# A two-pass pair kernel: product of the gates taken from copied projections in the first pass, logits scaled on ScalarE in the second

## Chip, cores and metric

The kernel runs on one core of a Trainium2 chip. The metric is the device time of one execution in microseconds (us). All data are float32.

## What is computed

The reference is a layer of two halves, each added to its input. x has the shape 1 x 512 x 512 x 128 (i, j and 128 channels). `_ln_c` and `_ln_t` normalize over the channels. In its essentials:

```python
# first half, on xn = _ln_c(x)
a = sigmoid((xn @ Wa1 + ba1) * (xn @ Wa2 + ba2))      # 16 channels
b = sigmoid((xn @ Wb1 + bb1) * (xn @ Wb2 + bb2))      # 16 channels
g = sigmoid(xn @ Wg + bg)                             # 128 channels
z = einsum('bikc,bkjc->bijc', a, b)
x = x + g * (_ln(z, ln2_g, ln2_b) @ Wz + bz)

# second half, on t = tokens of x, tn = _ln_t(t)
logits = einsum('bsd,ed->bse', tn, gate_w) + gate_b   # 64 experts
probs = softmax(logits, axis=1)                       # over the tokens
vals, idx = top_k(probs, 8)                           # 8 tokens for each expert
...                                                   # two small products for the chosen tokens
t = t + scatter of the results
```

## The kernel before

Positions are worked on in groups: 128 rows i by 8 columns j (GT = 8), that is 128 partitions by 8 tiles of 128 channels, 512 KB. There are 256 groups. The engines run two passes over them, each with its own order of instructions that is written out by hand; semaphores tie the engines together. Pages and diffs name VectorE DVE or `V`, ScalarE ACT or `A`, TensorE PE, GpSimd POOL or `G`, and SyncE SP.

**First pass** (`body1` of each engine, 16 groups u to a round). SP loads x of group n (L405). VectorE takes the statistics of its eight tiles (L855), and for each pair of groups runs a chain of small operations on 128x16 numbers, `norm_op`, that makes scale and shift: four operations of `spread_op`, nine of `root_op` (a reciprocal square root from an integer seed), and three for the shift, 16 in all, spread between the statistics. The last one (L825) lets GpSimd normalize seven tiles (L518); the eighth is VectorE's own (L904). TensorE transposes the tiles (L1306) in halves of four and, in the same half, multiplies those of the group before with all weights (L1309): 64 columns of projections and 128 of the gate, into PSUM banks 2 and 3 for the first half and 4 and 5 for the second. ScalarE then does, for each half, the sigmoid of the gate (L652), the copy of the first projections out of PSUM (L655, 128x128), and the copy of the next transposed half (L660). VectorE multiplies the second projections, still in PSUM, with that copy (`product`, L849, one for each half). TensorE may write the banks of a half again after that product (`prod_ready`, L1303). ScalarE takes the sigmoid of the product for a group two back (L668) into `ba_all`. a is also transposed (L1324), copied out by VectorE (L916) and stored; the gate is stored to memory.

**Second pass** (`body2`, eight groups u to a round). z is built slab by slab (L1338), moved and centred by VectorE (`take_z`, L932), squared by ScalarE (L686), summed by GpSimd, and normalized and transposed for later groups (L1344). Products of z with `w_z` (L1351) stand in PSUM; VectorE multiplies them with the gate in two halves (L999), GpSimd adds x (L584, L586), SP stores the result, and VectorE takes its statistics (L1029). TensorE's order in one step n is: transposes of y of group n-1 (L1372), logits of group n-2 (L1379), z with w_z of group n+1 (L1351), in even steps a product for z (L1338), in every fourth the turning of zn (L1344), and last the transposes of the scaled logits of group n-3 (L1408), which wait for `logit_ready` and `exp_done`. ScalarE's order in one step is: the copy of y of group n-1 (L711), which waits until the logits of n-2 are done, since they read the same buffer, then the negated maximum (L716) and the exponential (L720) of group n-4. VectorE's order is: both gatings, the maximum of n-4 (L1007), the scaling of the logits of n-3 (L1016, 128x512 by a root for each tile), the index of the maximum (L1021), `take_z` in odd steps, then the statistics with the chain of the pair before between them (`root2_op`, 13 operations, in even steps; the last three follow each other).

A tail gathers the best tokens of each expert and runs the two small products.

Of the kernel before, what the change touches and what calls it, by code (L numbers as in the profile page):

```python
# [13 lines left out]
P = 128  # L14
# [11 lines left out]
SEED_GAIN = 0.703952253  # L26
SEED_STEP = 2.38924456
STEP_GAIN = 0.375 * SEED_GAIN
ROOT_UNIT = 1.0 / (ROOT_CZ * STEP_GAIN) ** 2
UNIT = 1.0 / STEP_GAIN ** 2  # L30

# [10 lines left out]
CH1 = 15  # L42
CH2 = 13
CH3 = 13
# [8 lines left out]
def build(nc, x, Wa1, ba1, Wa2, ba2, Wb1, bb1, Wb2, bb2, ln2_g, ln2_b, Wg, bg, Wz, bz,  # L53
# [25 lines left out]
    gate_dram = nc.dram_tensor("gate_dram", (NG, P, GT, CZ), F32, kind="Internal").ap()  # L79
    cand_dram = nc.dram_tensor("cand_dram", (P, NCH, K + 1), F32, kind="Internal").ap()  # L80
# [4 lines left out]
    with ctx:  # L85
# [12 lines left out]
        w_z = sb("w_z", [P, HT, CZ])  # L98
# [3 lines left out]
        ARENA = 14928  # L102
# [17 lines left out]
        p1 = carve(2, HT, 2 * C)  # L120
        prod = carve(2, GT, 2 * C)
        at_out = carve(HT, P)
        st1 = carve(2, 2 * GT, 6)
        tmp1 = carve(5, 2 * GT)
# [14 lines left out]
        z_mask = carve(HT)  # L139
        assert top[0] <= g_at + 4 * GT * CZ  # L140
# [18 lines left out]
        tmp2 = carve(4, 2 * GT)  # L159
        yroot = carve(2, 2 * GT)  # L160
# [66 lines left out]
        weights_ready = sem("weights_ready")  # L227

# [156 lines left out]
        def _(sp):  # L385
# [105 lines left out]
        def _(pool):  # L491
# [17 lines left out]
            def body1(r):  # L509
                for u in range(U1):  # L510
# [6 lines left out]
                    for t in range(GT - 1):  # L517
                        norm = G.tensor_scalar(x_in[:, s, t], x_in[:, s, t], norm1[:, par, 0, i + t:i + t + 1],  # L518
                                               norm1[:, par, 1, i + t:i + t + 1], ALU.mult, ALU.add)
# [111 lines left out]
        def _(act):  # L631
            A = nc.scalar

            for j in range(GT):
                act.dma_start(wz_raw[j * C:(j + 1) * C, :], Wz).then_inc(weights_in, 16)
                act.dma_start(ln2_col[j * C:(j + 1) * C, 0:1], ln2_g.unsqueeze(1)).then_inc(weights_in, 16)
                act.dma_start(ln2_col[j * C:(j + 1) * C, 1:2], ln2_b.unsqueeze(1)).then_inc(weights_in, 16)


            def body1(r):  # L640
                for u in range(U1):
                    n = r * U1 + u
                    for half in range(2):
                        m, v = n - 1, (u - 1) % U1
                        if valid(m):
                            banks = psum[:, 2 + 2 * half:4 + 2 * half, 0:2 * (4 * C + CZ)].rearrange(
                                "p b (t c) -> p b t c", t=2)
                            act.wait_ge(proj_ready, 2 * m + half + 1)
                            if half == 0:
# [4 lines left out]
                            since(act, prod_ready, 2 * (m - 1) + half + 1)  # L654
                            A.activation(p1[:, half].rearrange("p (b t) c -> p b t c", b=2),  # L655
                                         banks[:, :, :, 0:2 * C], ACT.Copy).then_inc(p1_ready, 1)
                        if valid(n):
                            act.wait_ge(xt_psum, 2 * n + half + 1)
                            since(act, proj_ready, 2 * (n - 1) + half + 1)
                            A.activation(xT1[:, half], psum[:, half, :], ACT.Copy).then_inc(xt_ready, 1)  # L660
# [833 lines left out]
```

## Time and profile before

| | us |
|---|---|
| time, median of 3 runs (lowest to highest) | 3085.29 (3081.78 to 3092.1) |
| the profiled execution's own time | 3084.8 |
| its span, first to last instruction | 3083.1 |
| VectorE busy in the span | 2589.4 (84%) |
| TensorE busy (matmuls) | 2505.4 (81%) |
| GpSimd busy | 1748.8 (57%) |
| ScalarE busy | 1354.6 (44%) |

The profile is one execution. Shares over the whole span are means over two passes with different orders, so they are read by stretch. PEld is TensorE's loading of weights, which overlaps its matmuls. A row of the timeline starts with its start and its length; several instructions of one kind can be merged (x4). "idle before" is the time for which the engine stood still before the row, with the line that ended it. Neighbouring instructions of one engine overlap, so the distance from start to start is shorter than the length.

### The profile page before, as it was taken

The numbers are of one execution on the slowest core, as the hardware profiler recorded it, in microseconds if no ns is written. First come the engines' busy times: TensorE is split into PE (matmuls) and PEld (weight loads), VectorE is DVE, ScalarE is ACT, GpSimd is POOL, SyncE is SP. The second block draws the span as 40 slices with busy tenths as digits, with TensorE's granted clock in tenths as the row PEclk, the third lists the DMA queues.
The fourth block names the chain that finished last, engine by engine and source line by source line (L and its number), as shares of the span: only waits on it lengthen the run. The fifth ranks groups of instructions, "written<-read, shape, count | busy, mean of one in ns | idle before, by whom it ended". The sixth has DMA issues, their size and how long they took to land. (4 is left out here: it accounts for less than half of the span.)

```text
span 3083.1 us, 75376 instructions
## 1 busy us (share of the span) xinstructions
PE 2505.4 (81%) x16595; PEld 2079.9 (67%) x16595; DVE 2589.4 (84%) x10539; ACT 1354.6 (44%) x3008; POOL 1748.8 (57%) x2714
## 2 busy tenths in 40 slices
PE   5888888888888886788988888888888888877726
PEld 4777777777777775576776767667767666756514
DVE  6888888888888882699999998898999999998951
ACT  3766666666666663233333333333333333333310
POOL 4766666666666663565555555555555555544420
PEclk9999999999999998899999999999999989898957
DMA  4888888878887774687887877777777767788806
GB/s 157 256 253 247 254 248 247 253 248 251 247 250 251 250 243 148 204 280 257 272 279 255 278 270 247 242 255 260 267 257 270 264 237 269 258 289 319 319 31 222
DMA packets 276120, 763.25 MB, mean 248 GB/s; under 512 B 45563, under 2 KB 78781, under 8 KB 275645
## 3 DMA queue, kind: packets, MB, share of 16 engines
q1 hardware_dynamic: 246844, 739.94, 72.3%
q10 hardware_dynamic: 28416, 19.09, 2.1%
q8 instruction: 104, 1.70, 0.2%
q14 instruction: 244, 1.99, 0.2%
q0 software_dynamic: 512, 0.53, 0.1%
HBM read 471.74 MB, written 287.70 MB: 246 GB/s over the span
## 5 line engine op out<-in xcount | busy, mean ns | idle before, releaser
L518 POOL TENSOR_SCALAR arena<-arena 128x128 f32<-128x128 f32 x1792 | 776.3, 449 | 391.5 <-DVE arena L825 391.5
L1309 PE MATMUL psum<-w_all,arena 128*128 128x192 f32 x4096 | 913.4, 328 | 0.1
L1306 PE MATMUL psum<-ident,arena 128*128 128x128 f32 x2048 | 566.9, 277 | 180.5 <-DVE arena L849 159.9
L584 POOL TENSOR_TENSOR arena<-arena 128x512 f32<-128x512 f32 x256 | 324.3, 1267 | 679.0 <-DVE arena L999 450.3
L1309 PEld LDWEIGHTS psum<-w_all,arena 128*128 128x128 f32 x4096 | 627.8, 194 | 36.2 <-ACT arena L660 0.4
L711 ACT ACTIVATE arena<-psum 128x1024 f32<-128x1024 f32 x256 | 261.9, 1023 | 885.6 <-PE psum L1379 876.5
L855 DVE BATCH_NORM_STATS2 arena<-arena 128x6 f32<-128x128 f32 x2048 | 532.8, 282 | 1.7
L1029 DVE BATCH_NORM_STATS2 arena<-arena 128x6 f32<-128x128 f32 x2048 | 505.2, 282 | 11.2 <-POOL arena L586 8.9
L1379 PE MATMUL psum<-w_exp,arena 128*128 128x64 f32 x4096 | 510.0, 280 | 0.0
L1379 PEld LDWEIGHTS psum<-w_exp,arena 128*128 128x128 f32 x4096 | 504.9, 201 | 0.0
L652 ACT ACTIVATE arena<-psum 128x512 f32<-128x512 f32 x512 | 305.8, 597 | 357.5 <-PE psum L1309 351.9
L1306 PEld LDWEIGHTS psum<-ident,arena 128*128 128x128 f32 x2048 | 288.1, 141 | 253.8 <-issue 181.0
L1351 PE MATMUL psum<-w_z,arena 64*128 64x512 f32 x1024 | 307.0, 678 | 64.4 <-DVE arena L999 62.8
L999 DVE TENSOR_TENSOR arena<-psum,arena 128x512 f32<-128x512 f32 x512 | 328.0, 683 | 30.5 <-issue 17.1
L586 POOL TENSOR_TENSOR arena<-arena 128x512 f32<-128x512 f32 x256 | 324.0, 1266 | 0.0
L660 ACT ACTIVATE arena<-psum 128x512 f32<-128x512 f32 x512 | 310.2, 606 | 23.7 <-PE psum L1306 23.7
L1408 PE MATMUL psum<-ident,arena 128*128 128x128 f32 x1024 | 171.7, 294 | 155.1 <-ACT psum L720 155.0
L1372 PE MATMUL psum<-ident,arena 128*128 128x128 f32 x2048 | 293.7, 291 | 1.2 <-POOL arena L586 1.2
L1338 PEld LDWEIGHTS psum<-b_flat,arena 128*128 128x128 f32 x1024 | 193.2, 199 | 149.8 <-issue 116.6
L1408 PEld LDWEIGHTS psum<-ident,arena 128*128 128x128 f32 x1024 | 125.6, 150 | 248.8 <-issue 238.3
L1338 PE MATMUL psum<-b_flat,arena 128*128 (+1 forms) x1024 | 266.6, 406 | 31.8 <-DMA arena<-aT_dram 26.0
L1372 PEld LDWEIGHTS psum<-ident,arena 128*128 128x128 f32 x2048 | 256.1, 152 | 4.8 <-POOL arena L586 2.3
(187 smaller groups left out, 3123.2 us busy)
## 6 DMA issues: line engine op xcount, KB each, us to landing
arena<-in_x_dram SPq DMA_DIRECT2D x512, 512.0 KB, 4.5
gate_dram<-arena SPq DMA_DIRECT2D x256, 512.0 KB, 4.8
arena<-gate_dram SPq DMA_DIRECT2D x256, 512.0 KB, 5.8
out_dram<-arena SPq DMA_DIRECT2D x256, 512.0 KB, 3.1
arena<-aT_dram SPq DMA_DIRECT2D x128, 256.0 KB, 5.2
aT_dram<-arena SPq DMA_DIRECT2D x64, 256.0 KB, 3.1
b_flat<-in_L_ffn_weight_dram ACTq DMA_DIRECT2D x64, 256.0 KB, 5.5
b_flat<-in_L_ffn_weight_dram SPq DMA_DIRECT2D x32, 512.0 KB, 11.3
```

The source lines that it names most:

```text
L518: norm = G.tensor_scalar(x_in[:, s, t], x_in[:, s, t], norm1[:, par, 0, i + t:i + t + 1], norm1[:, par, 1, i + t:i + t + 1], ALU.mult, ALU ...
L584: G.tensor_tensor(yg[:, s, 0:HT], yg[:, s, 0:HT], xg[:, s, 0:HT], ALU.add)
L586: G.tensor_tensor(yg[:, s, HT:GT], yg[:, s, HT:GT], xg[:, s, HT:GT], ALU.add).then_inc(y_ready, 1)
L660: A.activation(xT1[:, half], psum[:, half, :], ACT.Copy).then_inc(xt_ready, 1)
L855: last = V.bn_stats(st1[:, u // 2 % 2, u % 2 * GT + t], x_in[:, u % NX1, t])
L999: V.tensor_tensor(tiles, psum[:, half, :], tiles, ALU.mult).then_inc(done, 1)
L1029: last = V.bn_stats(st2[:, u // 2 % 2, u % 2 * GT + t], yg[:, u % NX, t])
L1306: xt = PE.transpose(psum[:, half, t * P:(t + 1) * P], x_in[:, u % NX1, half * HT + t], ident[:, :])
L1309: pr = PE.matmul(psum[:, 2 + 2 * half + t // 2, at:at + 4 * C + CZ], xT1[:, half, t * P:(t + 1) * P], w_all[:, :], start=True, stop=True)
L1338: last = PE.matmul(psum[:, bank, 0:SLAB], at_in[:, slot, k], ba_all[:, k, c, z_cols(slab)], start=(k == 0), stop=(k == KB - 1))
L1372: last = PE.transpose(psum[:, 2 + t // HT, t % HT * P:(t % HT + 1) * P], yg[:, v % NX, t], ident[:, :])
L1379: last = PE.matmul(psum[:, 4 + v % 2, t * E:(t + 1) * E], yT[:, t * P:(t + 1) * P], w_exp[:, :], start=True, stop=True)
```

## The change

In the first pass ScalarE copies all 64 projection columns (`proj`, 128x256 for a half) and the copy, not the product, frees the PSUM banks (`p1_ready` in TensorE's wait). The product becomes one operation for a whole group, on two operands in SBUF, half a group later in VectorE's order, and its result is written so that the sigmoid reads it in order. It also waits for the sigmoid of the group before (`ab_ready`), as there is one buffer for it now. The normalization becomes (x - mean) * scale; the added 1 moves into ScalarE's copy of the transposed tiles. The root has eight operations with two quadratic factors instead of nine, so the chain of the first pass has 13 operations, all in even steps, and that of the second pass and of z has 12.

In the second pass the scaling of the logits moves to ScalarE, as eight copies of 128x64 with a scale read from SBUF for each tile, between the copy of y and the negated maximum. In even steps the first two operations of the chain stand between the two gatings, its last one stands in the following odd step, and `take_z` moves to the end of the even step. `w_z` is parked in memory during the first pass, to make room.

```diff
-CH1 = 15
-CH2 = 13
-CH3 = 13
+CH1 = 12
+CH2 = 12
+CH3 = 12
...
+            sp.dma_start(w_z, w_z_dram).then_inc(w_z_back, 16)
...
+            act.wait_ge(weights_ready, 1)
+            act.dma_start(w_z_dram, w_z_made).then_inc(w_z_parked, 16)
...
                             A.activation(g_out[:, v % 4, half * HT:(half + 1) * HT].rearrange("p (b t) c -> p b t c", b=2),
                                          banks[:, :, :, 4 * C:], ACT.Sigmoid).then_inc(g_ready, 1)
-                            since(act, prod_ready, 2 * (m - 1) + half + 1)
-                            A.activation(p1[:, half].rearrange("p (b t) c -> p b t c", b=2),
-                                         banks[:, :, :, 0:2 * C], ACT.Copy).then_inc(p1_ready, 1)
+                            if half == 0:
+                                since(act, prod_ready, m - 1)
+                            A.activation(proj[:, v % 2, half * HT:(half + 1) * HT].rearrange("p (b t) c -> p b t c", b=2),
+                                         banks[:, :, :, 0:4 * C], ACT.Copy).then_inc(p1_ready, 1)
...
-                        act.wait_ge(prod_ready, 2 * m + 2)
+                        act.wait_ge(prod_ready, m + 1)
...
                         A.activation(ba_all[:, bass.ds(blk, 2), :, bass.ds(g * GT, GT)],
-                                     prod[:, v % 2].rearrange("p t (w c) -> p w c t", w=2), ACT.Sigmoid).then_inc(ab_ready, 1)
+                                     prod.rearrange("p (w c) t -> p w c t", w=2), ACT.Sigmoid).then_inc(ab_ready, 1)
...
+                    k, w = n - 3, (u - 3) % U2
+                    if valid(k):
+                        act.wait_ge(l_psum, k + 1)
+                        since(act, lt_psum, k)
+                        act.sem_inc(act_gate, 1)
+                        act.wait_ge(chain2, (r * (U2 // 2) + (u - 3) // 2 + 1) * CH2)
+                        act.sem_inc(act_gate, 1)
+                        for t in range(GT):
+                            at = w % 2 * GT + t
+                            last = A.activation(logit[:, t], psum[:, 4 + w % 2, t * E:(t + 1) * E], ACT.Copy,
+                                                scale=yroot[:, w // 2 % 2, at:at + 1])
+                        last.then_inc(logit_ready, 1)
...
-                    def product(m, v, half):
+                    def product(m, v):
                         if valid(m):
-                            dve.wait_ge(p1_ready, 2 * m + half + 1)
-                            since(dve, ab_ready, m - 1)
+                            dve.wait_ge(p1_ready, 2 * m + 2)
+                            since(dve, ab_ready, m)
                             dve.sem_inc(dve_gate, 1)
-                            banks = psum[:, 2 + 2 * half:4 + 2 * half, 0:2 * (4 * C + CZ)].rearrange(
-                                "p b (t c) -> p b t c", t=2)
-                            V.tensor_tensor(prod[:, v % 2, half * HT:(half + 1) * HT].rearrange("p (b t) c -> p b t c", b=2),
-                                            banks[:, :, :, 2 * C:4 * C],
-                                            p1[:, half].rearrange("p (b t) c -> p b t c", b=2), ALU.mult).then_inc(prod_ready, 1)
+                            V.tensor_tensor(prod.rearrange("p w t -> p t w"), proj[:, v % 2, :, 2 * C:4 * C],
+                                            proj[:, v % 2, :, 0:2 * C], ALU.mult).then_inc(prod_ready, 1)
...
-                    product(n - 7, u - 7, 1)
...
-                    product(n - 6, u - 6, 0)
+                    product(n - 7, u - 7)
...
-                        for half, done in enumerate((gated_low, gated)):
-                            tiles = yg[:, s, half * HT:(half + 1) * HT].rearrange("p t c -> p (t c)")
-                            V.tensor_tensor(tiles, psum[:, half, :], tiles, ALU.mult).then_inc(done, 1)
+                        tiles = yg[:, s, 0:HT].rearrange("p t c -> p (t c)")
+                        V.tensor_tensor(tiles, psum[:, 0, :], tiles, ALU.mult).then_inc(gated_low, 1)
+                    if chains:
+                        dve.wait_ge(ybn_done, 2 * p + 2)
+                        dve.sem_inc(dve_gate, 1)
+                        chain(0, 1)
+                    chain_last()
+                    if valid(n):
+                        tiles = yg[:, s, HT:GT].rearrange("p t c -> p (t c)")
+                        V.tensor_tensor(tiles, psum[:, 1, :], tiles, ALU.mult).then_inc(gated, 1)
...
-                        V.tensor_tensor(logit, psum[:, 4 + w % 2, :].rearrange("p (t e) -> p t e", e=E),
-                                        root.unsqueeze(2).to_broadcast([P, GT, E]), ALU.mult).then_inc(logit_ready, 1)
...
-                    step = z_step(r, h, rr, u - 1) if u % 2 == 1 else None
-                    if step:
-                        take_z(*step, 7)
...
+                    step = z_step(r, h, rr, u) if u % 2 == 0 and bn else None
+                    if step:
+                        take_z(*step, 7)
                     chain(10)
-                    chain(11)
-                    chain(12)
...
                         if projects:
-                            since(pe, prod_ready, 2 * (m - 1) + half + 1)
+                            since(pe, p1_ready, 2 * (m - 1) + half + 1)
```

## Rows read from the trace of the kernel before

**Rows 1.** Busy time by stretch: start:end, length, engines, granted clock, DMA share, GB/s.

```profile
44.90:1180.00 1135.10, 967.60 (x6352) 857.00 (x6352) 963.75 (x4831) 777.59 (x1787) 766.46 (x1771) 1.00 0.80 247
...
1263.00:2700.00 1437.00, 1245.47 (x8076) 998.24 (x8076) 1331.49 (x4668) 482.38 (x1025) 810.98 (x762) 0.94 0.77 262
2700.00:2928.00 228.00, 170.66 (x1180) 135.66 (x1180) 208.39 (x745) 72.70 (x152) 107.45 (x88) 0.94 0.87 313
```

**Rows 2.** Instruction groups, 1263 to 2700: busy us, mean ns | idle before, releasers.

```profile
L999 DVE TENSOR_TENSOR arena<-psum,arena 128x512 f32<-128x512 f32 x440 | 281.9, 683 | 24.6 <-issue 13.7 <-PE psum L1351 5.5
```

**Rows 3.** Waits, 100 to 1150: total us, times, longest.

```profile
PE psum L1306 <- DVE arena L849: 150.0, 230, 1.7
...
DVE arena L849 <- ACT arena L655: 107.0, 118, 2.9
```

**Rows 4.** Timeline of VectorE in one pair of the first pass: start, length.

```profile
705.80 0.18 DVE L825 TENSOR_SCALAR arena<-arena 128x16 f32<-128x16 f32 x1
...
708.31 0.29 DVE L849 TENSOR_TENSOR arena<-psum,arena 128x128 f32<-128x128 f32 x1 [0.73 <-ACT arena L655]
...
713.38 0.69 DVE L916 COPY arena<-psum 128x512 f32<-128x512 f32 x1
713.98 0.28 DVE L849 TENSOR_TENSOR arena<-psum,arena 128x128 f32<-128x128 f32 x1
...
714.82 0.17 DVE L825 TENSOR_SCALAR arena<-arena 128x16 f32<-128x16 f32 x1
```

**Rows 5.** Timeline of VectorE and ScalarE near the end of the first pass.

```profile
1168.35 0.29 DVE L849 TENSOR_TENSOR arena<-psum,arena 128x128 f32<-128x128 f32 x1 [1.62 <-ACT arena L655]
...
1171.41 0.27 ACT L655 ACTIVATE arena<-psum 128x128 f32<-128x128 f32 x1
1171.57 0.61 ACT L660 ACTIVATE arena<-psum 128x512 f32<-128x512 f32 x1
...
1171.86 0.29 DVE L849 TENSOR_TENSOR arena<-psum,arena 128x128 f32<-128x128 f32 x1 [1.56 <-ACT arena L655]
```

**Rows 6.** Timeline of TensorE in the second pass, after idle times of several lengths.

```profile
2075.98 1.52 PE L1351 MATMUL psum<-w_z,arena 64*128 64x512 f32 x4 [2.30 <-DVE arena L999]
...
2085.42 2.00 PE L1338 MATMUL psum<-b_flat,arena 128*128 128x256 f32 x8
...
2830.66 0.84 PE L1408 MATMUL psum<-ident,arena 128*128 128x128 f32 x4 [1.72 <-ACT psum L720]
...
2832.99 2.55 PE L1379 MATMUL psum<-w_exp,arena 128*128 128x64 f32 x16
...
2881.33 0.63 PE L1408 MATMUL psum<-ident,arena 128*128 128x128 f32 x4 [1.72 <-ACT psum L720]
```

**Rows 7.** The page's costliest groups: GpSimd's normalization.

```profile
L518 POOL TENSOR_SCALAR arena<-arena 128x128 f32<-128x128 f32 x1792 | 776.3, 449 | 391.5 <-DVE arena L825 391.5
```

**Rows 8.** Timeline of TensorE and ScalarE in one step of the last slab.

```profile
2858.81 1.28 PE L1379 MATMUL psum<-w_exp,arena 128*128 128x64 f32 x10
2860.02 1.13 PE L1351 MATMUL psum<-w_z,arena 64*128 64x512 f32 x4
2860.20 1.02 ACT L711 ACTIVATE arena<-psum 128x1024 f32<-128x1024 f32 x1 [3.48 <-PE psum L1379]
...
2861.45 0.66 ACT L720 ACTIVATE psum<-psum,arena 128x512 f32<-128x512 f32 x1
...
2862.03 0.19 ACT L720 ACTIVATION_READ_ACCUMULATOR psum<-psum,arena 128x1 f32 x1
...
2862.37 0.63 PE L1408 MATMUL psum<-ident,arena 128*128 128x128 f32 x4 [1.22 <-ACT psum L720]
...
2863.71 1.90 PE L1379 MATMUL psum<-w_exp,arena 128*128 128x64 f32 x16
```

**Rows 9.** ScalarE's groups in the tail, without and with a pointer operand (L743).

```profile
L743 ACT ACTIVATE arena<-arena 64x8 f32<-64x8 f32 x1 | 0.3, 287 | 0.0
L742 ACT ACTIVATE arena<-arena 64x2 f32<-64x2 f32 x1 | 0.2, 204 | 16.7 <-DVEq L1178 16.7
```

More of the change, by code:

```diff
@@ L25 @@
 SEED = 0x5F1FFFF9
[L26 to L30, printed above, removed]
+ROOT_GAIN = 0.76283453
+ROOT_A = (-2.0 * 1.68908173, 1.68908173 ** 2 + 0.69757253 ** 2)
+ROOT_B = (-2.0 * 0.35966216, 0.35966216 ** 2 + 0.97660152 ** 2)
+ROOT_UNIT = 1.0 / (ROOT_CZ * ROOT_GAIN) ** 2
+UNIT = 1.0 / ROOT_GAIN ** 2
 GT = 8
@@ L97, in build @@
         w_exp = sb("w_exp", [P, E])
-        w_z = sb("w_z", [P, HT, CZ])
         gate_b_col = sb("gate_b_col", [P, 1])
-        ARENA = 14928
+        ARENA = 15424
         arena = sb("arena", [P, ARENA])
@@ L159, in build @@
         tmp2 = carve(4, 2 * GT)
+        w_z = carve(HT, CZ)
         yroot = carve(2, 2 * GT)
@@ L648, in body1 @@
                             act.wait_ge(proj_ready, 2 * m + half + 1)
+                            if isinstance(m, int) and m == 0 and half == 0:
+                                act.wait_ge(w_z_parked, 16)
                             if half == 0:
@@ L768, in _, with root_op @@
             for j in range(HT):
-                V.tensor_scalar(w_z[:, j, :], wz_fold, z_mask[:, j:j + 1], None, ALU.mult)
+                V.tensor_scalar(w_z_made[:, j, :], wz_fold, z_mask[:, j:j + 1], None, ALU.mult)
             V.drain().then_inc(weights_ready, 1)
-            def root_op(i, v, y, t):
+            def root_op(i, v, y, t, q):
                 if i == 0:
@@ L857, in stats @@
                                 last.then_inc(bn_done, 1)
-                    product(n - 7, u - 7, 1)
-                    if chains:
-                        if even:
-                            dve.wait_ge(bn_done, 2 * b + 2)
-                            since(dve, xn_high, 2 * b - 2)
-                            dve.sem_inc(dve_gate, 1)
-                            chain(0, 1)
-                        else:
-                            chain(13)
+                    if chains and even:
+                        dve.wait_ge(bn_done, 2 * b + 2)
+                        since(dve, xn_high, 2 * b - 2)
+                        since(dve, xn_own, 2 * b - 2)
+                        dve.sem_inc(dve_gate, 1)
+                        chain(0, 1)
                     if valid(n):
@@ L872, in body1 @@
                         chain(2, 3)
-                    else:
-                        chain(14)
                     stats(1)
@@ L877, in body1 @@
                         chain(4)
-                    else:
-                        chain(15)
                     stats(2)
@@ L960, in _, with root2_op @@
                 take_z(zi, 1, zi % C, 7 - zi % 2)
-            def root2_op(i, par, base):
+            def root2_op(i, par, base, groups=0):
                 st = st2[:, par]
@@ L967, in root2_op @@
                     dve.sem_inc(dve_gate, 1)
+                if i == 5:
+                    since(dve, logit_ready, groups)
+                    dve.sem_inc(dve_gate, 1)
                 if i < 4:
@@ L984, in chain, with chain_last @@
                             for i in ops:
-                                root2_op(i, cpar, cbase)
+                                root2_op(i, cpar, cbase, 2 * p - 2)
+                    def chain_last():
+                        done = r * (U2 // 2) + (u - 3) // 2
+                        if not even and valid(done, NPAIR):
+                            root2_op(CH2 - 1, (u - 3) // 2 % 2, done * CH2)
                     def finish(*ops):
@@ L1351, in make_h @@
                     last = PE.matmul(psum[:, half, :], znT[rows, u // ZB % 2, u % ZB],
-                                     w_z[rows, :, :].rearrange("p t c -> p (t c)"), start=True, stop=True)
+                                     w_z[rows].rearrange("p t c -> p (t c)"), start=True, stop=True)
                 last.then_inc(h_psum, 1)
```

90 lines of the change are left out of this document (36 added, 54 removed).

## The prediction

> **What bounds the kernel now.** I read the busy time by stretch first, then the waits, then the timeline of one step of each pass. Lengths are us. The profiled execution took 3084.8: a span of 3083.1 and 1.7 around it, 0.5 below the median of 3085.29, so a difference against one holds for the other.
>
> The first pass, from its first product to its last, is the stretch 44.9 to 1180: 1135.1, or 1135.1 / 128 = 8.87 for a pair of groups. No engine fills it: VectorE 85%, TensorE 85%, DMA 0.80 [rows 1]. The second pass has two parts: 1263 to 2700 with 440 gatings, two to a group, hence 220 groups at 6.53 or 110 pairs at 13.06; and 2700 to 2928, the last 36 groups at 6.33, where z is all but done. VectorE is busy for 93% and 91% of them [rows 1, 2].
>
> The waits of the first pass name a lock-step: TensorE's transposes wait 150.0 for VectorE's product (L849), and that product waits 107.0 for ScalarE's copy (L655) [rows 3]. VectorE reads the second projections out of PSUM at two fixed places of its own order; until then TensorE can't reuse the banks, and VectorE in turn stands still until ScalarE has copied the first projections of a late half. In a steady pair of 9.02 (L825 to L825) the reader sees one such idle of 0.73 [rows 4].
>
> **First pass, part by part.** ScalarE now copies both projections, and TensorE waits for that copy alone. TensorE's pace without VectorE in its way is seen at the end of the pass, where only products are left on VectorE: 1168.35 to 1171.86 is 3.51 for a group, 7.0 for a pair, ScalarE's three operations and its sigmoid included [rows 5]. The copy doubles to 256 columns a half. The present one takes 0.27, and the next operation starts 0.16 after it [rows 5], so I put the growth at 0.11 a half (by columns), bounds 0 and 0.27 (a whole second copy). ScalarE, 69% busy [rows 1], has room: 4 x 0.11 = 0.44 a pair. The 256 transposes of a, at the 0.63 / 4 = 0.16 of such a one [rows 6], add 0.3 a pair: TensorE's floor is 7.3.
>
> VectorE: from 9.02 goes the idle of 0.73; three chain operations, 0.17 each [rows 4], partly hidden behind their neighbours, which I take as 0.4 together; and four products of 0.28 become two of 256 columns. The change keeps both inputs of the product in SBUF and writes it with a stride. Its price is between 0.28 (the present half) and 0.69 (L916, 512 columns) [rows 4]; I take 0.45, nearer to the first, since it has half of L916's columns: 4 x 0.28 - 2 x 0.45 = 0.22. That leaves 7.67 in a pair with a copy for a (0.69), and 7.3 in the mean, as half of the pairs have one. Should each product also wait for one of GpSimd's normalizations (0.45 each [rows 7]) and cost 0.69, it is 8.3; with 0.28 and no wait 7.0.
>
> DMA: x and the gate (512 KB each by their shapes) and a's share (64 KB) are 1.114 MB a group. 247 GB/s at a share of 0.80 [rows 1] is 309 GB/s at 1, hence 3.6 a group, 7.2 a pair. GpSimd works 14 x 0.45 = 6.3 a pair [rows 7]; the earlier end of the shorter chain starts it sooner, and it stays below the rest. Subtract-then-multiply in place of multiply-then-add has the same operands and sizes: nothing.
>
> Three resources stand at 7.2 to 7.3 and won't mesh perfectly; I add 0.4 and take 7.7, bounds 7.3 and 8.3: (8.87 - 7.7) x 128 = 150 less, between 73 and 200. What is late next is DMA and TensorE together. The new wait for ab_ready holds VectorE until the sigmoid of the group before is through. Behind it stand the statistics, and GpSimd behind those; but it comes once a group, and its sigmoid ends a whole group earlier in ScalarE's order: nothing.
>
> Parking w_z: one store of 256 KB on ScalarE's queue before any projection is ready, and one load ahead of the second pass on SP's queue, in front of the first loads there: 256 KB at 309 GB/s, at most 1 once. One operation less in the chain of z is visible once, below 1. These cancel.
>
> **Second pass, part by part.** VectorE loses the scaling, one chain operation and the stall at the end of the chain; z's subtraction moves to fill a gap. All of this takes from VectorE, but the time now goes to another loop. From 2858.81 TensorE makes the logits of group n-2 (L1379), ending at 2860.09. ScalarE's copy of the next y (L711), which overwrites their operand, starts at 2860.20; behind it in ScalarE's order come the negated maximum and the exponential (2861.45, its accumulator read ending at 2862.22); TensorE's transpose of the logits (L1408) waits for that until 2862.37; behind it on TensorE stand the transposes of y and the next logits, which end at 2865.61 [rows 8]. From end to end 5.52, all in series: 2.28 from logits to transpose, 3.24 from there. The odd groups of the first part and the last slab run close to this loop already; where z's products are added TensorE needs about 6.
>
> The change puts eight scalings (L1016's work) into ScalarE's order between L711 and the exponential, so all eight lie in this loop. What one costs: the 128-column copy takes 0.27, and the next starts 0.16 after [rows 5]; with 64 columns that is 0.22, and 0.10 to the next. A scale read from SBUF adds the 0.08 by which the operation with a pointer exceeds the one without, 0.287 against 0.204 as read at L743 and L742 [rows 9]: 0.30 in all, and 0.20 to the next with the present overlap of about 0.1. Eight are 1.6. Bounds: 0.8 if the pointer is hidden, 2.4 if nothing overlaps. Nearest is 0.2, because the overlap in the rows is a constant and not a share. The loop becomes 5.52 + 1.6 = 7.12. VectorE, at 13.06 a pair before losing work, isn't the bound any more; its new wait for z at the end of the even groups is covered by that slack. So (14.24 - 13.06) x 110 = 130 and (7.12 - 6.33) x 36 = 28: 158 more.
>
> In its section What ACT_TABLE_LOAD costs, the page ScalarE: Activation LUTs of the Trainium skill gives 186 ns, 0.833 ns a column, 93 ns for each pointer operand and an overlap of 93 ns. For 64 columns that is 0.24 from start to start by estimate, eight in 1.9; the pass would then grow by 235 in place of 158. The rows agree on the pointer (83 ns against 93) and are a little shorter in all.
>
> The clock comes on top. In the loop TensorE has only L1351 (1.13) and, in even groups, z (2.00) to do while ScalarE works; the transpose now comes 3.88 after the logits. Even groups idle for 0.8, odd ones for 2.8, or 2.2 where zn is turned. An idle of 2.30 was followed by the lower level, 1.2 GHz: L1351 took 1.52 in place of 1.13. After an idle of 1.72 I find both: 2.4 GHz at 2881.33, where L1408 takes 0.63, and the lower level at 2830.66, from where to the end of the logits (2835.54) it is 4.88 in place of 3.24 [rows 6]. The extra of 1.64 lies in the loop. I let the clock fall in 6 of 10 of the 110 + 36 groups concerned, more often than not since their idle is longer than 1.72: 146 x 1.64 x 0.6 = 144, bounds 0 and 239.
>
> **The sum.** 3084.8 - 150 + 158 + 144 = 3237.
>
> **The rivals.** A. As above, 3237, by itself 3130 to 3400. For it: the chain in rows 8 has no gap into which the scalings fit.
> B. The same loop, but the clock holds: 3084.8 - 150 + 158 = 3093. For it: an idle of 1.72 did not always bring the clock down. Against: 2.2 and 2.8 are longer.
> C, the other side: the pointer costs nothing from start to start, eight scalings 0.8, loop 6.32. The second pass is then (12.64 - 13.06) x 110 = 46 shorter, with some 60 lost to the clock (idle 2.0 in the odd groups, falls in part), and the first pass's 150 wins: 2949. It decides at eight scalings of 1.0, or 0.13 each, where the loop meets 6.53. For it: the rows show operations overlapping by 0.1, and the fetch of a pointer might do so too. Against: the 0.287 beside 0.204.
> D. The first pass gains only 40, because product and GpSimd block each other or DMA queues up, and the second pass goes as in A: 3084.8 - 40 + 302 = 3347.
>
> **How the numbers follow.** A 0.53, B 0.15, C 0.22, D 0.10. A difference below 0.3% (9) can't be told from no change. Faster: C, a third of B and a little of A make 0.27; same 0.05, slower 0.68. Range 2955 to 3400: half of C and the upper ends of A and D are left out.
>
> **What would show it.** First pass: no wait of TensorE for L849, a pair at 7.7 instead of 8.87, DMA share above 0.9. Second pass: L1408 waiting for the exponential in every group; the eight copies 0.20 apart; ScalarE's L711 to exponential 1.6 longer; VectorE idle, waiting for TensorE; a lower granted clock. I am wrong if the scalings follow each other at 0.11, if VectorE stays above 90% busy in the second pass, or if the first pass stays at 8.5 or more.

## The result and the profile after

The changed kernel takes 3806.54 us (median; 3780.45 to 3814.72) against 3086.93 (3081.78 to 3092.1) for the kernel before, a ratio of 1.2317 (95% interval 1.2253 to 1.238). Its profiled execution took 3805.32, with a span of 3803.6. The prediction was 3237, range 2955 to 3400: slower, as forecast, but by 720 and not by 152, and far outside the range.

Line numbers here are those of each kernel's own file. In the changed one L523 is GpSimd's normalization, L858 the product, L665 the copy of the projections, L678 the sigmoid of the product, L721 the copy of y, L731 the eight scalings, L738 the negated maximum, L742 the exponential, L1305 the transposes of x, L1408 those of the logits, L1372 those of y, L1379 the logits, L1350 the product with `w_z`, and L1337 the one for z.

Busy time by stretch after (columns as in rows 1: PE, PEld, VectorE, ScalarE, GpSimd, clock, DMA share, GB/s):

```profile
49.70:1450.00 1400.30, 1009.40 (x6245) 833.56 (x6244) 920.86 (x4174) 769.63 (x1751) 1400.30 (x1751) 1.00 0.64 198
1556.00:3320.00 1764.00, 1432.36 (x8044) 1131.78 (x8044) 1159.56 (x4307) 826.83 (x2739) 811.38 (x760) 0.84 0.63 212
3320.00:3640.00 320.00, 241.64 (x1189) 190.89 (x1188) 189.57 (x716) 133.88 (x452) 109.40 (x90) 0.68 0.67 227
```

In the first pass one engine is now busy without a gap: GpSimd, 1400.30 of 1400.30, where it had 766 of 1135 [rows 1]. In the second pass VectorE falls from 93% to 66%, only ScalarE has more to do (34% to 47%), and the clock from 0.94 to 0.84, in the last slab to 0.68.

From first to last product the first pass takes 1425 (1135 before); from first to last gating the second takes 2082 (1662 before). So 290 and 420 of the 720 lie in the passes, and 10 around them. Both passes missed: the first was to be 150 shorter, the second 302 longer.

What the first pass waits for, 100 to 1400 (columns as in rows 3), and GpSimd's normalization on the page, the counterpart of rows 7:

```profile
DVE arena L815 <- POOL arena L523: 405.0, 116, 4.5
PE psum L1305 <- POOL arena L523: 362.4, 464, 1.6
```

```profile
L523 POOL TENSOR_SCALAR arena<-arena 128x128 f32<-128x128 f32 x1792 | 1434.8, 816 | 30.6 <-DVE arena L810 30.6
```

The lock-step of rows 3 is gone: nobody waits long for the product any more. Instead VectorE's chain and TensorE's transposes wait for GpSimd, whose normalization takes 816 ns where it took 449 [rows 7]. A pair is 14 normalizations that follow each other at about 0.8, or 11.2, and 1425 / 128 is 11.1.

The serial loop of the second pass, the counterpart of rows 8 (timeline of TensorE and ScalarE, chosen rows of three groups in a row):

```profile
2704.76 1.02 ACT L721 ACTIVATE arena<-psum 128x1024 f32<-128x1024 f32 x1 [4.32 <-PE psum L1379]
2705.69 1.74 ACT L731 ACTIVATE arena<-psum,arena 128x64 f32<-128x64 f32 x8
2707.26 0.26 ACT L738 ACTIVATE arena<-arena 128x1 f32<-128x1 f32 x1
2707.67 0.66 ACT L742 ACTIVATE psum<-psum,arena 128x512 f32<-128x512 f32 x1
...
2708.59 0.63 PE L1408 MATMUL psum<-ident,arena 128*128 128x128 f32 x4 [0.94 <-ACT psum L742]
2709.06 1.04 PE L1372 MATMUL psum<-ident,arena 128*128 128x128 f32 x8
2709.93 1.90 PE L1379 MATMUL psum<-w_exp,arena 128*128 128x64 f32 x16
2711.93 1.02 ACT L721 ACTIVATE arena<-psum 128x1024 f32<-128x1024 f32 x1 [3.48 <-PE psum L1379]
...
2715.74 0.63 PE L1408 MATMUL psum<-ident,arena 128*128 128x128 f32 x4 [2.86 <-ACT psum L742]
2716.32 1.51 PE L1372 MATMUL psum<-ident,arena 128*128 128x128 f32 x8
2717.62 3.51 PE L1379 MATMUL psum<-w_exp,arena 128*128 128x64 f32 x16
2721.06 2.08 PE L1350 MATMUL psum<-arena 64*128 64x512 f32 x4
2723.07 3.78 PE L1337 MATMUL psum<-b_flat,arena 128*128 x8
2726.64 0.82 PE L1408 MATMUL psum<-ident,arena 128*128 128x128 f32 x4
```

From L721 to L721 it is 7.17 (predicted 7.12); the eight scalings take 2707.26 - 2705.69 = 1.57 of it (predicted 1.6). After the odd group's idle of 2.86 the clock falls to the lower of its two levels, 1.2 GHz: the logits take 3.51 instead of 1.90, L1350 2.08 instead of the 1.13 of a full clock [rows 6], z's product 3.78 instead of 2.00 [rows 6]. The next transposes of logits are issued behind that product and come 10.90 after the last ones.

### The profile page after: what moved, and what is told of

It is laid out like the page before. It is cut to its first block and busy times, and to the rows that moved or that the text cites. A ratio compares the mean times of both kernels' runs of the same rounds, so it can differ in the third digit from the quotient of the medians.

```text
span 3803.6 us, 75413 instructions
## 1 busy us (share of the span) xinstructions
PE 2827.6 (74%) x16595; PEld 2264.6 (60%) x16595; DVE 2361.5 (62%) x9507; ACT 1775.1 (47%) x5056; POOL 2410.3 (63%) x2714
## 5 line engine op out<-in xcount | busy, mean ns | idle before, releaser
L523 POOL TENSOR_SCALAR arena<-arena 128x128 f32<-128x128 f32 x1792 | 1434.8, 816 | 30.6 <-DVE arena L810 30.6
L1305 PE MATMUL psum<-ident,arena 128*128 128x128 f32 x2048 | 587.6, 288 | 413.3 <-POOL arena L523 413.2
L721 ACT ACTIVATE arena<-psum 128x1024 f32<-128x1024 f32 x256 | 262.2, 1024 | 1033.5 <-PE psum L1379 1023.7
L1379 PE MATMUL psum<-w_exp,arena 128*128 128x64 f32 x4096 | 621.1, 318 | 0.0
L1379 PEld LDWEIGHTS psum<-w_exp,arena 128*128 128x128 f32 x4096 | 620.4, 239 | 0.0
L1305 PEld LDWEIGHTS psum<-ident,arena 128*128 128x128 f32 x2048 | 287.4, 140 | 556.6 <-POOL arena L523 542.8
L1408 PE MATMUL psum<-ident,arena 128*128 128x128 f32 x1024 | 188.5, 315 | 418.0 <-ACT psum L742 417.1
L1408 PEld LDWEIGHTS psum<-ident,arena 128*128 128x128 f32 x1024 | 135.0, 163 | 539.9 <-issue 533.3
L731 ACT ACTIVATE arena<-psum,arena 128x64 f32<-128x64 f32 x2048 | 446.5, 337 | 2.9 <-issue 1.4
L1350 PE MATMUL psum<-arena 64*128 64x512 f32 x1024 | 360.2, 787 | 4.1 <-DVE arena L1016 3.2
L815 DVE TENSOR_TENSOR arena<-arena 128x16 f32<-128x16 f32 x256 | 85.2, 333 | 443.4 <-POOL arena L523 443.1
L1337 PE MATMUL psum<-b_flat,arena 128*128 (+1 forms) x1024 | 318.9, 465 | 30.4 <-DMA arena<-aT_dram 24.6
L1337 PEld LDWEIGHTS psum<-b_flat,arena 128*128 128x128 f32 x1024 | 225.7, 232 | 193.4 <-issue 152.0
L1372 PE MATMUL psum<-ident,arena 128*128 128x128 f32 x2048 | 329.0, 314 | 0.6 <-POOL arena L591 0.3
## 6 DMA issues: line engine op xcount, KB each, us to landing
b_flat<-in_L_ffn_weight_dram SPq DMA_DIRECT2D x32, 512.0 KB, 11.2
```

The costliest lines, as they stand in the source:

```text
L731: last = A.activation(logit[:, t], psum[:, 4 + w % 2, t * E:(t + 1) * E], ACT.Copy, scale=yroot[:, w // 2 % 2, at:at + 1])
L1305: xt = PE.transpose(psum[:, half, t * P:(t + 1) * P], x_in[:, u % NX1, half * HT + t], ident[:, :])
L1337: last = PE.matmul(psum[:, bank, 0:SLAB], at_in[:, slot, k], ba_all[:, k, c, z_cols(slab)], start=(k == 0), stop=(k == KB - 1))
L1350: last = PE.matmul(psum[:, half, :], znT[rows, u // ZB % 2, u % ZB], w_z[rows].rearrange("p t c -> p (t c)"), start=True, stop=True)
L1372: last = PE.transpose(psum[:, 2 + t // HT, t % HT * P:(t % HT + 1) * P], yg[:, v % NX, t], ident[:, :])
L1379: last = PE.matmul(psum[:, 4 + v % 2, t * E:(t + 1) * E], yT[:, t * P:(t + 1) * P], w_exp[:, :], start=True, stop=True)
```

## Experiments

The theory after this reading: two causes, each enough to make the kernel slower. The operation pair of GpSimd's normalization (the two arithmetic operations that its one instruction does) sets the first pass; the scalings in ScalarE's order set the second, half by the loop and half by the clock. The lengths of the passes (first to last product; first to last gating) and the time of the profiled execution:

| kernel | first pass | second pass | time |
|---|---|---|---|
| before | 1135 | 1662 | 3084.8 |
| changed | 1425 | 2082 | 3805.3 |
| before, subtract alone | 1399 | 1651 | 3339.8 |
| before, ScalarE scaling alone | 1135 | 2054 | 3483.7 |
| before, seven pairs of operations | 1130 | 1653 | 3070.8 |
| changed, multiply then add | 1038 | 2090 | 3426.7 |
| changed, VectorE scaling | 1422 | 1628 | 3340.5 |
| changed, constant scale | 1422 | 1738 | 3454.5 |
| changed, three times h | 1424 | 1855 | 3578.9 |
| changed, add then multiply, VectorE scaling | 1004 | 1614 | 2907.1 |
| the same, product in order | 987 | 1620 | 2896.0 |
| changed, add then multiply, scalings first | 998 | 1680 | 2965.0 |
| the same, root earlier, product in order | 987 | 1678 | 2951.8 |

The times of the table are those of the profiled executions. Where no ratio stands below, there was one execution only; what is read from its time is 6% or more, or lies in the rows. The diffs below are shortened: `...` stands for what is left out, and x, mean, y and shift for the slices of one tile.

**The operation pair, undone in the changed kernel.** The shift, -mean * y, takes one operation more in the chain.

```diff
-G.tensor_scalar(x, x, mean, y, ALU.subtract, ALU.mult)
+G.tensor_scalar(x, x, y, shift, ALU.mult, ALU.add)
```

> The changed kernel with the normalization of GpSimd and of VectorE's own tile put back to multiply-then-add; one more chain operation forms -mean*scale, and everything else of the change stays. Theory (the order of the two operations sets GpSimd's price, 816 ns against 449 ns): GpSimd's normalization falls to some 0.45 us, the first pass is no longer set by GpSimd and takes 980 to 1140 us instead of 1425, the whole 3805 - 285 to 445, that is 3360 to 3520. Rival (the one product on two operands in SBUF disturbs GpSimd's reading and writing): GpSimd's row stays near 0.8 us and the time within 1% of 3805.

```profile
L523 POOL TENSOR_SCALAR arena<-arena 128x128 f32<-128x128 f32 x1792 | 858.0, 493 | 217.1 <-DVE arena L838 217.1
```

GpSimd's row falls to 493 ns, the first pass to 1038, the whole to 3405.58 (median of 2, ratio 1.1031, 1.0858 to 1.1205). The rival is out: the new product is still there, and GpSimd is fast beside it. It stays 44 ns above the 449 of before; why was not tested.

**The operation pair, done alone in the kernel before.**

> The kernel before with one thing of the change: the normalization as subtract-then-multiply, on GpSimd and on VectorE's own tile (the chain makes the mean with as many operations as before, the added 1 goes into ScalarE's copy of the transposed tiles). The copies, the two products and the second pass are those of before. Theory (the pair subtract, multiply costs GpSimd 0.80 us wherever it stands): 14 x 0.8 = 11.2 us for a pair, above the 8.87 of the pair before; the first pass goes to about 1425 us, the whole to 3370 to 3390. Rival (it is the changed order of the first pass, one product half a group later, that makes it long): the whole stays within 1% of 3085.

```profile
L518 POOL TENSOR_SCALAR arena<-arena 128x128 f32<-128x128 f32 x1792 | 1407.8, 799 | 31.4 <-DVE arena L825 31.4
```

The same line that took 449 ns [rows 7] takes 799, with little changed around it (the same number of operations in the chain, a bias in ScalarE's copy), and 391.5 of idle time ahead of it become 31.4. The first pass is 1399, near the 1425 expected; the whole, 3339.8, is 30 below the expectation, which had taken the first pass of the changed kernel whole.

**Which pairs are slow.** Each of GpSimd's seven tiles gets its own pair.

> The kernel before, with a different pair of operations for each of the seven tiles that GpSimd normalizes, on lines of their own (tile 0 multiply, add as before; 1 subtract, multiply; 2 add, multiply; 3 multiply, subtract; 4 multiply, multiply; 5 add, add; 6 one multiply alone). Values of six of the seven tiles are therefore not the normalized ones; the sizes and the order of all work are those of before. Theory (only multiply-then-add is one step for GpSimd): tile 0 takes 0.45 us, tiles 1 to 5 about 0.8 us, tile 6 0.4 to 0.45. Rival (the subtraction is the slow part): tiles 0, 2, 4, 5 and 6 at 0.45, tile 1 and perhaps 3 at 0.8. Rival (GpSimd is slow only beside the changed kernel's other work): all seven at 0.45. Five slow tiles of seven make 2 x (5 x 0.8 + 2 x 0.45) = 9.8 us of GpSimd for a pair against 8.87 for the pair before: the first pass then grows by up to 130 us, to 3090 to 3215; with one or two slow tiles the time stays near 3090.

The lines of the seven (times of one: lowest, median, highest in ns; first and last start):

```profile
L520 POOL TENSOR_SCALAR arena<-arena x256: 436/447/585, 33.9 to 1166.0; 128x128 f32<-128x128 f32 x128
L522 POOL TENSOR_SCALAR arena<-arena x256: 795/802/911, 34.3 to 1166.4; 128x128 f32<-128x128 f32 x128
L524 POOL TENSOR_SCALAR arena<-arena x256: 437/446/548, 35.2 to 1167.2; 128x128 f32<-128x128 f32 x128
L526 POOL TENSOR_SCALAR arena<-arena x256: 792/799/873, 35.7 to 1167.6; 128x128 f32<-128x128 f32 x128
L528 POOL TENSOR_SCALAR arena<-arena x256: 437/444/557, 36.5 to 1168.4; 128x128 f32<-128x128 f32 x128
L530 POOL TENSOR_SCALAR arena<-arena x256: 797/803/945, 36.9 to 1168.8; 128x128 f32<-128x128 f32 x128
L532 POOL TENSOR_SCALAR arena<-arena x256: 597/602/693, 37.7 to 1169.6; 128x128 f32<-128x128 f32 x128
```

None of the three expectations holds whole. It is not the order that counts: add, multiply (L524) is as fast as multiply, add (L520) and multiply, multiply (L528). Both pairs with a subtraction (L522, L526) take 0.80, but so does add, add (L530), and one multiplication alone (L532) takes 0.60, more than two. The runs show the prices, not their reason. Nor is a subtraction slow by itself: in the kernel before GpSimd subtracts one 128x512 tensor from another (L562) in 1276 ns and adds two (L584) in 1267. Three slow tiles and one of 0.60 make 2 x (3 x 0.445 + 3 x 0.80 + 0.60) = 8.7 a pair, just below the 8.87 of before, and the first pass stays at 1130.

**The scaling, undone in the changed kernel, and done alone in the kernel before.** The eight copies on ScalarE against the one operation on VectorE:

```diff
-                        for t in range(GT):
-                            last = A.activation(logit[:, t], psum[...], ACT.Copy, scale=yroot[...])
+                        V.tensor_tensor(logit, psum[...], root.unsqueeze(2).to_broadcast([P, GT, E]), ALU.mult)
```

> The changed kernel with only the scaling of the logits put back on VectorE as one operation of 128x512; chains, the place of take_z and the whole first pass stay as changed. Theory (the eight copies on ScalarE lengthen the serial loop from 5.5 to 7.1 us a group): the loop goes back to 5.5, the second pass from 2083 to 1600 to 1700 us, the whole 3805 - 380 to 480, that is 3325 to 3425, with the first pass at 1425 as before. Rival (the moved chain and the moved take_z are what made the second pass longer): the second pass stays above 1900 us and the time above 3620.

> The kernel before with one thing of the change: the logits scaled on ScalarE by eight copies; the chain, take_z and the first pass are those of before. Theory (the copies alone make the second pass long, by the loop and by the clock): the second pass grows by as much as it fell when the scaling was put back, some 450 us, to a whole of 3490 to 3560. Rival (the copies cost their 1.6 us a group, 158 us over what the step took, and the rest came with the moved chain and the moved take_z): the whole is 3230 to 3300.

Undone, the second pass goes from 2082 to 1628 and the whole to 3336.74 (ratio 1.0808, 1.0742 to 1.0875); done alone, it goes from 1662 to 2054, a whole of 3483.7, 6 below the range expected, as the pass grew by 392 and not by 450. The moved chain and `take_z` are no cause of the loss: with VectorE's scaling the second pass is 34 shorter than before. Beside ScalarE's copies it is 28 longer with them (2082 against 2054), which hardly stands clear of the spread of the changed kernel's own times (3780 to 3815).

**The price of the pointer.** One edit, `scale=yroot[...]` to `scale=0.125`.

> The changed kernel with the constant 0.125 as scale of the eight copies instead of a scale read from SBUF for each tile; the logits are then not scaled by the root. Theory A (most of a copy's cost is the fetch of its scale): a copy falls from 0.20 to about 0.11 us, the eight from 1.6 to 0.9, the loop from 7.15 to 6.4, the second pass by some 180 us or more, to a whole of 3560 to 3640. Theory B (the cost is that of eight instructions, whatever their scale is): the copies stay at 0.20 and the time within 1% of 3805.

Timeline of ScalarE and TensorE, a step of the first part:

```profile
2700.50 1.03 ACT L731 ACTIVATE arena<-psum 128x64 f32<-128x64 f32 x8
...
2701.33 0.28 ACT L738 ACTIVATE arena<-arena 128x1 f32<-128x1 f32 x1
...
2702.69 0.63 PE L1408 MATMUL psum<-ident,arena 128*128 128x128 f32 x4 [0.16 <-ACT psum L742]
...
2709.14 0.63 PE L1408 MATMUL psum<-ident,arena 128*128 128x128 f32 x4 [1.56 <-ACT psum L742]
...
2722.03 1.09 PE L1408 MATMUL psum<-ident,arena 128*128 128x128 f32 x4 [2.15 <-ACT psum L742]
```

The eight take 2701.33 - 2700.50 = 0.83, or 0.104 each, and the loop 6.45. The pointer therefore costs (1.57 - 0.83) / 8 = 0.093 a copy, and no overlap hides it. In its section What ACT_TABLE_LOAD costs, the page ScalarE: Activation LUTs of the Trainium skill gives 93 ns for each pointer operand; the run agrees. The second pass falls by 344 to 1738, more than expected: 0.74 x 256 = 189 is the loop; the other 155 are put down to the clock, which is 0.94 between 1550 and 2900 again. A shorter loop leaves TensorE shorter idles in the odd groups: 2.15 in place of 2.86, and 1.56 in place of 2.27 where zn is turned.

**The clock by itself: more work, less time.** TensorE issues the product with `w_z` three times in odd steps, with the same result.

```diff
-                        make_h(u + 1)
+                        make_h(u + 1, 3 if u % 2 else 1)
```

> The changed kernel with the product of z and w_z issued three times in odd steps, with the same result each time: 2 x 1.1 us of work more for TensorE in a step in which it stands idle for 2.9 us before the transposes of the logits. Theory (TensorE's idle time lets its clock fall, and each fall costs what the doubled matmuls cost): with the gap filled the granted clock of the second pass stays near 0.94, and the whole falls by 130 to 230 us although there is more work, to 3575 to 3675. Rival (the clock is a by-product, the loop of waits sets the time): the whole stays at 3805 or grows, up to 128 x 2.2 = 280 us.

Busy time by stretch, and TensorE's timeline around an odd step and, at 3139.64, in an even one near the end:

```profile
1556.00:2900.00 1344.00, 1176.78 (x7652) 868.79 (x7652) 997.58 (x3704) 710.22 (x2351) 695.61 (x651) 1.00 0.71 239
...
3100.00:3412.00 312.00, 251.02 (x1450) 185.96 (x1446) 204.22 (x763) 145.04 (x487) 119.99 (x101) 0.85 0.73 247
```

```profile
2607.76 0.63 PE L1408 MATMUL psum<-ident,arena 128*128 128x128 f32 x4 [0.94 <-ACT psum L742]
...
2609.10 1.90 PE L1379 MATMUL psum<-w_exp,arena 128*128 128x64 f32 x16
2610.93 2.85 PE L1350 MATMUL psum<-arena 64*128 64x512 f32 x12
...
2614.92 0.63 PE L1408 MATMUL psum<-ident,arena 128*128 128x128 f32 x4 [1.15 <-ACT psum L742]
...
3139.64 0.63 PE L1408 MATMUL psum<-ident,arena 128*128 128x128 f32 x4 [2.87 <-ACT psum L742]
```

Up to 2900 the idle before L1408 is 1.15 instead of 2.86, the clock stays at 1.00 (0.85 in the changed kernel over the same times), and the loop takes 7.16 in the odd group too. The time is 3578.9, 226 below the changed kernel, although 127 times 2.85 - 1.13 = 1.7 us of matmuls are added. From 3100 on z is done, the even groups idle for 2.87 unfilled, and the clock is 0.85 again. The second pass is 1855, or 7.25 a group: this is the loop with little of the clock left in it, 193 above the kernel before. The other 227 of the 420, or somewhat more, are the clock's.

**Both costs taken out.** The mean is made with the opposite sign, so that add, multiply serves, and VectorE scales.

```diff
-V.scalar_tensor_tensor(mean, tmp1[:, 0], 0.5, st[:, :, 4], ALU.mult, ALU.add)
+V.scalar_tensor_tensor(mean, tmp1[:, 0], -0.5, st[:, :, 4], ALU.mult, ALU.subtract)
...
-G.tensor_scalar(x, x, mean, y, ALU.subtract, ALU.mult)
+G.tensor_scalar(x, x, mean, y, ALU.add, ALU.mult)
```

> The changed kernel with its two costs taken out: the mean is made with the opposite sign, so that GpSimd and VectorE add and then multiply (add, multiply took GpSimd 0.446 us where subtract, multiply took 0.802), with no operation more in the chain; and the logits are scaled on VectorE as before. Kept are the copies of all projections, the one product, the shorter root, the spread chain and the moved take_z. Theory (the other parts of the change are worth what the two earlier runs show, 97 us in the first pass and 34 in the second): 3085 - 97 - 34 = 2954, between 2930 and 2975, below the kernel before. Rival (the two gains need each other's costs, for instance because the second pass starts from another state): 3040 to 3090.

It takes 2924.49 (ratio to before 0.9461, 0.9442 to 0.9481), faster than both kernels, and 6 below the lower end of what was expected of it. The first pass, 1004, is 34 shorter than with the extra chain operation of the first experiment.

**The price of the product.** The product written tile by tile, the order in which it is read, and the sigmoid strided as in the kernel before:

```diff
-V.tensor_tensor(prod.rearrange("p w t -> p t w"), proj[...], proj[...], ALU.mult)
+V.tensor_tensor(prod, proj[...], proj[...], ALU.mult)
```

> The version with added mean and VectorE's scaling (2924 us), with the product written in the order of its operands, tile by tile, so that ScalarE's sigmoid reads it strided as in the kernel before. Theory (the product costs VectorE 0.62 us, not the 0.45 of the sum, since its result is written with a stride): it falls to about 0.45, the sigmoid goes back from 0.42 to 0.67 us. Rival (two operands in SBUF cost that much, whatever the order of the result): the product stays at 0.6, the sigmoid is 0.67 all the same, and the first pass does not get shorter. Either way the whole moves by less than 1% of 2924.

Groups of the first pass, with the strided write and then in order (busy us, mean ns; L846 is the product in both):

```profile
L846 DVE TENSOR_TENSOR arena<-arena 128x256 f32<-128x256 f32 x256 | 159.8, 624 | 12.8 <-ACT b_flat L678 11.7
L678 ACT ACTIVATE b_flat<-arena 128x256 f32 (+1 forms) x256 | 107.5, 420 | 172.7 <-DVE arena L846 156.6 <-issue 13.7
```

```profile
L678 ACT ACTIVATE b_flat<-arena 128x256 f32 (+1 forms) x256 | 169.2, 661 | 96.7 <-DVE arena L846 92.4 <-issue 4.1
L846 DVE TENSOR_TENSOR arena<-arena 128x256 f32<-128x256 f32 x256 | 107.1, 418 | 14.7 <-ACT b_flat L678 12.7 <-issue 0.6
```

Whoever walks with a stride pays: 0.21 on VectorE, or 0.24 on ScalarE. Two operands in SBUF cost nothing that shows in the mean: 418 for the product in order, against the 425 of `take_z`'s operation of as many columns, which reads one operand from PSUM. The page Vector Engine (DVE) Microarchitecture Reference of the Trainium skill (section Measured stream behaviour on trn2) puts hops of 4 KiB with every element at about 0.65 cycle an element more, and small steps above that; it has no row for the step here, 32 bytes. By estimate, with the 0.96 GHz given there, that is 256 x 0.65 / 0.96 = 173 ns or more; the run shows 206 (624 - 418). Since ScalarE has room and VectorE not, the order of the operands is the better one: 987 for the first pass, 2904.77 for the whole, ratio 0.9417 (0.939 to 0.9445). It is the fastest version measured, though the 0.7% to the version above hardly stand clear of the two intervals.

**The same copies in another place.** The scalings stay on ScalarE, but ahead of the copy of y, in the stretch in which ScalarE waits for the logits.

> The changed kernel with added mean (add, multiply) and the eight scaling copies kept on ScalarE, but placed ahead of the copy of y instead of behind it. There ScalarE stood idle for 2.7 to 4.3 us a step, waiting for the logits of the next group. Theory (the copies cost the time only because they stand between the copy of y and the exponential, in the serial loop): with the same eight copies of 0.2 us the loop goes back to about 5.5 us, the granted clock to about 0.95, and VectorE is relieved of 0.67 us a group; the whole is 2780 to 2925. Rival (the copies cost ScalarE or TensorE's clock wherever they stand): the second pass stays near 2080 us and the whole near 3385.

The second pass is 1680, not 2082, so the same eight copies cost 400 by their place alone, loop and clock together. But it does not fall below the 1614 of VectorE's scaling, and the time lies above what the theory had and far below the rival's. The waits of the second pass, 1200 to 2700, name what is new:

```profile
ACT arena L726 <- DVE arena L810: 376.4, 111, 5.6
...
ACT arena L733 <- PE psum L1379: 105.1, 94, 3.2
```

L726 are the copies, L733 the copy of y, L810 the last operation of the root: ScalarE now waits for VectorE's chain once a pair, and the copy of y stands behind that wait. The time is 2968.1, ratio 0.9621 (0.9594 to 0.9648).

**The root half a step earlier.** The last operation of the chain at the end of the even step.

> The version with the scaling copies ahead of the copy of y (2968 us), with the root's last operation moved back to the end of the even step (before, it stood behind the first gating of the odd step, and ScalarE's copies waited for it 111 times, 376 us in the second pass), and with the product written tile by tile (VectorE 0.42 us in place of 0.62). Theory (that wait stretched the odd steps): the wait goes; the second pass falls from 1680 us below the 1615 of the version that scales on VectorE, to 1500 to 1600, and the whole, with 20 us less in the first pass, to 2760 to 2880. Rival (ScalarE's copies press on the loop in another way, for instance by a late copy of y, or the clock falls more often): the second pass stays at 1640 to 1680 and the whole at 2910 to 2950.

This theory fell. ScalarE waits for the root as before (357, 108 times), the second pass is 1678, and the whole 2956.69 (ratio 0.9587, 0.9529 to 0.9645). Moving the last operation was not enough; that the chain as a whole comes late, since it runs between the statistics of the even step, is argued and not shown. In this kernel `take_z` also stands ahead of the chain's last two operations, and VectorE waits there for the product for z (62.8 in 34 times). Neither an earlier chain nor a later `take_z` was tried.

## Why the prediction was right or wrong

**GpSimd, wrong, and the largest miss.** The step that failed is "Subtract-then-multiply in place of multiply-then-add has the same operands and sizes: nothing", and with it "GpSimd works 14 x 0.45 = 6.3 a pair ... and it stays below the rest". That is true of VectorE's own tile (336 ns before, 340 after) and false on GpSimd: 449 became 816, 6.3 became 11.2, and this pair is the whole first pass. No row of before showed another pair of operations on GpSimd, so the step asked for bounds from both sides, and I gave it none. What would have warned me was in the text: the other work of a pair ends at 7.7, and 7.7 / 14 = 0.55 a tile is the price from which GpSimd decides, a mere 0.10 above the 0.45 assumed. The prediction's own sign of being wrong, a first pass at 8.5 or more, came at 11.1.

**The rest of the first pass, right.** 7.7 a pair, 150 less, was predicted. With add, multiply the pair is 1004 / 128 = 7.85, 131 less; with the product in order 7.71, 148 less, at a DMA share of 0.91 ("above 0.9") and with TensorE busy for 96%, the two that were to come next:

```profile
47.00:1000.00 953.00, 915.87 (x6127) 834.51 (x6126) 887.58 (x4102) 793.71 (x1721) 812.25 (x1719) 0.99 0.91 286
```

The product was put at 0.45: it is 0.42 in order and 0.62 as written, so the stride, which the sum named and did not price by itself, was the mis-sized term. The copy grows from 0.27 to 0.38, the 0.11 assumed. The bound of 8.3 does not follow from its terms: two products a pair, each with a wait of 0.45 and a price of 0.69, make 7.3 + 2 x 0.45 + 2 x 0.24 = 8.7, and the least gain some 20 instead of 73.

**The loop, right.** Predicted 7.12, measured 7.17; eight scalings 1.57 against 1.6, 0.2 apart as the rows had it. The rival C needed a hidden pointer; the constant scale builds exactly that, and gives a loop of 6.45 (C: 6.32) and a second pass of 1738: 76 above the 1662 of before, where C had 14 (46 less, and 60 for the clock). With the first pass's 150 such a kernel would still have been the faster one, by estimate (3085 - 150 + 76 = 3011); what rules C out is the pointer, at 0.093 a copy. The loop's part is at most 193 by the run with the filled idle, against 158.

**The clock, right in kind, too small in size.** The term of 144 was mis-sized: 227 is what filling the idle gives back. Two factors are short. Of the 256 groups, 105 took over 2.1 for their logits instead of 1.9 (17 with the idle filled); the sum had 88 falls. And a fall was priced at the 1.64 that the logits and transposes lose [rows 6]; the timeline after shows that it reaches further, over z's product, so that one costs up to 10.90 - 7.16 = 3.7. In the mean it is 227 / (105 - 17) = 2.6 by estimate. The upper bound of 239 covers 227 only by letting every group concerned fall.

**Sum and sign.** Against 3237 the miss is 568: 440 in the first pass, 118 in the second, 10 around them. The sign came out for the reason given and for a second one that the sum had at nothing: the second pass alone makes the kernel slower by 13%, GpSimd alone by 8%. With GpSimd's pair undone the changed kernel is still 10% slower, so the sign is not luck. The first pass's gain, 131 as built, could not be seen in the changed kernel, since GpSimd set the pass.

## What to carry to other kernels

An operation with the same operands and sizes is not the same price on every engine: where a change alters the operation on an engine near the bound, work out the price at which it becomes the bound, and measure that first. Work that is moved to an idle engine costs by its place more than by its length: here the eight copies cost some 400 in the serial loop and 66 ahead of it (1680 against 1614). Where TensorE waits in a loop, count the clock too: filling the wait with work that nobody needs made this kernel 226 faster.

## What the runs showed of the hardware

GpSimd on 128x128 float32 with two scalars from SBUF: 0.45 for multiply, add; add, multiply; and multiply, multiply; 0.80 for subtract, multiply; multiply, subtract; and add, add; and 0.60 for a single multiplication, which is more than for the fast pairs. Beside the changed first pass, multiply, add and add, multiply took 0.49. On VectorE the change from multiply, add to subtract, multiply made no difference (336 and 340 ns). Between 1556 and 2900 TensorE's granted clock was 1.00 where the longest regular idle was cut from 2.86 to 1.15, and 0.85 where it was not; in the last stretch of the same filled run, where idles of 2.87 were left, it was 0.85.
